# A recommendation tower on eight cores: the second partial round of the first dense layer at steps 21 and 22, and the last block turned at step 23

## What was changed

The two halves of the second round are placed behind the transforms of steps 21 and 22 (24 and 26 before). Block 9 is turned at the start of step 23, its first step of use (22 before). The assertion is loosened from "later than" to "not earlier than" the step that ends the round's last tile. The waits are derived from the tables: `turn(9)` now also waits until both halves of the second round are kept, since they use `x_ps` ahead of it.

```diff
-TURN_STEP = {n: FIRST[n] - (n == 9) for n in range(1, BLOCKS)}
+TURN_STEP = {n: FIRST[n] for n in range(1, BLOCKS)}
...
-ROUND_STEPS = {(0, 0): 14, (0, 1): 16, (1, 0): 24, (1, 1): 26}
+ROUND_STEPS = {(0, 0): 14, (0, 1): 16, (1, 0): 21, (1, 1): 22}
 ROUND_AT = {step: key for key, step in ROUND_STEPS.items()}
 for (r, half), step in ROUND_STEPS.items():
-    assert TILE_STEP[ROUNDS[r][-1]] < step
+    assert TILE_STEP[ROUNDS[r][-1]] <= step
```

## The computation

```python
e = jnp.stack([tbl_f[ids[:, f]] for f in range(40)], axis=1)        # 2048 x 40 x 32
iidx, jidx = jnp.triu_indices(40, k=1)
z = jnp.einsum('bpd,pde,bpe->bp', e[:, iidx], bilinear_matrices, e[:, jidx])
h = jnp.concatenate([z, dense_ctx], axis=1)                         # 2048 x 796
h = jnp.maximum(h @ W_top1 + b_top1, 0.0)                           # 512
h = jnp.maximum(h @ W_top2 + b_top2, 0.0)                           # 256
y = h @ W_top3
```

## Baseline

| what | before |
| --- | --- |
| time, median of 3 runs (lowest to highest) | 184.15 us (183.70 to 184.29) |
| the profiled execution's own time | 185.79 us |
| span of its slowest core (core 6) | 184.0 us |
| spans of the other cores | 180.3 to 181.9 us |
| TensorE busy in the span | 112.8 us (61%) |
| VectorE busy in the span | 71.0 us (39%) |
| GpSimd busy (the gathers' issue) | 60.7 us (33%) |
| granted TensorE clock on core 6, 130 to 140 us | 1.00 |
| granted clock, 140 to 147.2 us | 0.59 |
| granted clock, 147.2 to 152 us | 0.54 |
| granted clock, 152 us to the end | 1.00 |

### Its profile

The page is one execution under the profiler, slowest core; times in us unless marked ns, Lnnn a source line. Parts: engine busy times, 40 slices in busy tenths (PEclk is TensorE's granted clock), DMA queues, the critical chain, the costliest instruction groups (busy, mean ns, idle before and its releaser), DMA issues.

```text
span 184.0 us, 2406 instructions; the slowest of 8 cores (180.3 to 184.0 us)
## 1 busy us (share of the span) xinstructions
PE 112.8 (61%) x1034; PEld 66.4 (36%) x1034; DVE 71.0 (39%) x68; ACT 14.8 (8%) x31; POOL 60.7 (33%) x68
## 2 busy tenths in 40 slices
PE   6599400760480088239609802999782098999985
PEld 4586100330150043114305401756341044655772
DVE  2716600040270057217505900464788008674200
ACT  2400000000000000000000000102000000101042
POOL 2122214455543444545445255544444400000000
PEclk9879975576579559855965995799998559999999
DMA  5899993000000000000000000000000000000000
GB/s 55 207 349 276 311 323 110 11 7 7 11 7 10 8 11 7 7 11 13 7 11 7 11 7 7 11 12 7 11 10 4 11 0 0 4 0 4 0 0 0
DMA packets 6252, 8.57 MB, mean 47 GB/s; under 512 B 1857, under 2 KB 3666, under 8 KB 6242
## 3 DMA queue, kind: packets, MB, share of 16 engines
q1 hardware_dynamic: 4018, 7.36, 13.9%
q0 software_dynamic: 2048, 1.05, 3.6%
q10 hardware_dynamic: 176, 0.01, 0.1%
HBM read 8.42 MB, written 0.00 MB: 46 GB/s over the span
## 4 chain that ended last, share of the span: by engine, by line
DMA 51%; POOL 16%; issue 15%; PE 13%; DVE 2%; POOLq 1%; ACT 1%
DMA E<-in_tbl,idx 50%; POOL E L259 16%; PE x_ps L339 3%; PE t_ps L318 2%; DVE prod L500 2%; PE t_ps L407 2%; PE z_ps L330 2%; PE x_ps L346 2%; DMA idx<-in_ids 1%; PE t_ps L339 1%; POOLq L113 1%; PE z_ps L412 1%; PE t_ps L346 1%; PE x_ps L300 0%; ACT X L419 0%
## 5 line engine op out<-in xcount | busy, mean ns | idle before, releaser
L259 POOL DMA_INDIRECT E<-in_tbl,idx x64 | 60.5, 946 | 84.9 <-DMA E<-in_tbl,idx 72.4
L500 DVE TENSOR_TENSOR prod<-t_ps,X 128x1024 f32<-128x1024 f32 x45 | 53.4, 1221 | 90.0 <-ACT X L419 46.5
L318 PE MATMUL t_ps<-X,W 32*128 32x256 f32 x420 | 36.8, 455 | 7.0 <-DVE prod L500 6.5
L300 PE MATMUL x_ps<-ident,E 128*128 128x128 f32 x16 | 5.3, 430 | 57.2 <-DMA E<-in_tbl,idx 57.2
L330 PE MATMUL z_ps<-prod,picks 128*32 128x256 f32 x420 | 35.7, 446 | 0.0
L318 PEld LDWEIGHTS t_ps<-X,W 32*128 32x128 f32 x420 | 23.2, 214 | 23.4 <-issue 11.5
L300 PEld LDWEIGHTS x_ps<-ident,E 128*128 128x128 f32 x16 | 2.2, 196 | 60.4 <-DMA E<-in_tbl,idx 60.0
L330 PEld LDWEIGHTS z_ps<-prod,picks 128*32 128x32 f32 x420 | 12.6, 121 | 17.2 <-issue 10.8
L339 PE MATMUL x_ps<-z,w 128*128 128x256 f32 x48 | 12.9, 418 | 0.5 <-ACT X L419 0.5
L419 ACT ACTIVATE X<-x_ps 128x256 f32<-128x256 f32 x10 | 3.8, 383 | 110.6 <-PE x_ps L300 99.1
L339 PEld LDWEIGHTS x_ps<-z,w 128*128 128x128 f32 x48 | 10.0, 212 | 2.7 <-ACT X L419 0.9
(11 more groups left out here) (34 smaller groups left out, 25.9 us busy)
## 6 DMA issues: line engine op xcount, KB each, us to landing
W<-in_w SPq DMA_DIRECT2D x11, 320.0 KB, 10.5
w<-in_w SPq DMA_DIRECT2D x7, 256.0 KB, 11.4
hot<-in_hot SPq DMA_DIRECT2D x2, 512.0 KB, 8.1
E<-in_tbl,idx POOLq DMA_INDIRECT x64, 2.4
w<-in_w SPq DMA_DIRECT2D x1, 512.0 KB, 13.7
dense<-in_dense SPq DMA_DIRECT2D x1, 128.0 KB, 7.4
spread<-in_spread SPq DMA_DIRECT2D x1, 64.0 KB, 3.4
ident<-in_ident SPq DMA_DIRECT2D x1, 64.0 KB, 9.1
```

What stands on the lines that cost most here:

```text
L259: pool.indirect_dma_start(out=E[:, e, bt, s * EMB:(s + 1) * EMB], out_offset=None, in_=tables[f], in_offset=bass.IndirectOffsetOnAxis(ap=i ...
L300: last = pe.transpose(x_ps[:, 0, bt * P:(bt + 1) * P], E[:, n - HOT, bt, :], ident[:, :])
L318: last = pe.matmul(t_ps[:, bank_of(q, a), h, :], W[rows, g // CHUNK, g % CHUNK * P:(g % CHUNK + 1) * P], X[rows, GROUPS[g][1], :], start=T ...
L500: nc.vector.tensor_tensor(product[:, 2 * part:2 * part + 2, :, :], t_ps[:, slot:slot + 2, :, :], target, ALU.mult).then_inc(multiplied, 1)
```

## On the chip

The edit saved 2.9% of the run time.

| what | before | with the change |
| --- | --- | --- |
| time, median of 3 runs (lowest to highest) | 184.15 us (183.70 to 184.29) | 178.55 us (177.78 to 179.75) |
| ratio to before, 95% interval | | 0.9709 (0.9618 to 0.98) |
| profiled execution's own time | 185.79 us | 178.55 us |
| span of the slowest core | 184.0 us | 176.7 us |
| spans of the other cores | 180.3 to 181.9 us | 172.4 to 176.7 us |

A forecast was written before the change was run, and what follows sets the result against it. TensorE's program order, including its wait for the last gather, was taken as the bound. Core 0 would end 5.5 us earlier (0.9 + 4.6), cores meeting near 175.7; plus 1.8 us gives 177.4 us, range 175.4 to 179.6.

The forecast's parts named there:

- TensorE's program order as the bound: In steps 22 to 27 TensorE's program order sets the end; it waits for the last gather 7.85 us on core 6.
- 8.4 us between the end of step 21 and the turn: Ahead of block 9's turn: two round halves of 2.85 us, step 22 about 2.2, ScalarE's copy 0.60, some waits.
- 27.5 us from the turn to the end: On core 0, block 9's turn starts at 148.1 us and the core ends at 175.6.
- The two hold-ups of VectorE: Behind the turn, VectorE's idle times caused by the second round's halves vanish: 2 x (2.51 - 0.19) = 4.6 us.
- core 6, with the long wait, gain 8.7 us: Core 6: turn at 147.8 us, hardly later; product of step 23 about 4 us earlier; end about 175.3.
- core 0, with a shorter one, 5.5: Core 0: product of step 23 comes 0.9 us earlier, hold-ups save 4.6; it ends 5.5 us earlier, at 175.6.
- the clock would help "a little": Around the filled wait the clock, 0.59 and 0.54 before against 1.00 where TensorE kept working, should help a little.
- meet near 175.7 us: The cores' ends come together near 175.7 us; adding the profiled execution's 1.8 us over its span gives 177.4.
- part of the idle time as overspent on core 0: On core 0 the moved work exceeds the 5.16 us wait, so the turn starts at 148.1 us instead of 144.82.
- the round as nearly free where the gather lands late: On core 6, with its 7.85 us wait, the turn comes at 147.8 us, hardly later than before.

## Looking back

### Why the prediction was right, and where it missed

The main cause: before, the slowest core was one whose last gather landed late, TensorE stood still until then, and from the turn of the last block, which the landing lets go, to the end of the span it took 36.8 us. The change leaves 27.65 us behind that turn, and makes the turn wait for work that TensorE has at hand, up to ScalarE's copy of its sums, instead of the last gather. Shown by taking work away: with the last two gathers left out, the kernel before took 178.67 us instead of 183.47, its late turns came 3.7 us earlier behind the turn of block 8 and the distance behind them stayed, so the landing did set its end; with the same left out of the changed kernel, the turn stayed 16.9 to 17.5 us behind the turn of the block before it (16.9 to 17.7 with all gathers).

The 9.15 us that are gone behind the turn (36.8 less 27.65) come from three parts, read from the runs; they add up to 9.0:

- Step 22's sum and transform, now ahead of the turn: 2.6 us. With the clock up, the kernel before with two gathers fewer took 34.8 us from the turn to the end; with the turn alone put into step 23 it took 32.2.
- The clock: 2.0 us. In the kernel before with two gathers fewer, that distance was 34.8 us on cores where the clock stayed up (granted 1.00 around the turn) and mostly 36.8 on cores where it did not (granted 0.62 to 0.81).
- The two stretches in which half a round held VectorE up: 4.4 us. With the turn in step 23, the wait filled by matmuls whose results are thrown away and the round left in its old steps, the distance was 32.1 us; with the change it is 27.65. The two idle times of VectorE, before the products of steps 25 and 27, shrank by 4.5 us together (2.51 and 2.49 us before, 0.28 and 0.26 after).

Against that stands the price: the turn comes 16.9 to 17.7 us behind that of block 8 instead of 12.7 to 16.4. On the slowest core of before, from the turn of block 8 to the end, the gain is 53.1 - 44.8 = 8.3 us; the slowest cores after, 4 and 6, had turned block 8 1.0 us later (131.90 instead of 130.89), which gives the 7.3 us between the spans, 184.0 and 176.7. The profiled execution of before was 1.6 us above the median of its runs, so the medians differ by 5.6.

Point by point:

- The prediction took TensorE's program order as the bound, with the wait for the gather in it: right. The trace of before has TensorE idle for 7.85 us on core 6 while step 22's sum, whose inputs were there, stood behind the turn. The Trainium skill, "TensorE: Matmul & The Clock Gate", Part 2, step 1, says that matmuls stay in program order and only weight loads are pulled ahead. The trace agrees: no matmul passed the waiting turn in those 7.85 us.
- It put 8.4 us between the end of step 21 and the turn: measured 8.42 on cores 0 and 4. The terms that it names (two halves of 2.85 us, 2.2 for step 22, 0.60 for the copy) add up to 8.5 before any waits; the groups overlap by about a tenth each, which makes up for the waits.
- It gave 27.5 us from the turn to the end (148.1 to 175.6 on core 0): measured 27.65. The two hold-ups of VectorE, put at 4.6 us, measured 4.4. It called the product behind such a hold-up that of step 26; it is that of step 25, and the second is that of step 27, which changes nothing in the sum.
- It let core 6, with the long wait, gain 8.7 us and core 0, with a shorter one, 5.5: from the turn of block 8 to the end, core 6 of before took 53.1 us and core 0 50.2, against 44.8 on core 6 and 44.6 on core 0 after, 8.3 and 5.6 less.
- It said that the clock would help "a little". This was undersized: the low clock cost 2.0 us behind the turn, against 2.6 for step 22's move, and before the change all eight cores ran the turn and the sum behind it slow (0.69 and 1.94 us, 0.41 and 1.07 after). The sum held it unnamed, since it counted the turn, the sum and the transform behind the wait at their full-clock lengths. The granted clock was 0.54 behind the idle wait before and is 1.00 behind the filled one. The Trainium skill, "TensorE: Matmul & The Clock Gate", Part 1, "What's actually happening", has the throttled clock as the default that activity lifts; the trace agrees, with those two numbers.
- The step that missed is that the cores would "meet near 175.7 us", which gave 177.4 us. They end between 172.4 and 176.7. With the gather out of the way, each core ends 44.6 to 45.4 us behind its own turn of block 8, and those turns stand between 127.82 and 131.90 us. The two cores on which the forecast was worked out, 6 and 0, had both turned block 8 near 130.9 us before, so that their sums met; the others had done so between 127.5 and 130.7, which the forecast leaves out. The 1.0 us by which the slowest cores were later is most of the 1.15 us between the forecast and the time. How late the latest of these turns comes differs between executions (three runs of the changed kernel took 177.78 to 179.75 us), so that the forecast came this near is in part luck.
- It counted part of the idle time as overspent on core 0, and the round as nearly free where the gather lands late. Both hold: with the second round left out of the changed kernel, a core with an early gather took 40.1 us from the turn of block 8 to the end, 4.5 less than with it, about what the round's hold-ups had cost in its old place (4.4); a late core took 44.7 us, as with the round. The time without the round was 175.77 us, 2.8 us less by the medians; since the intervals overlap and the slowest cores' distances agree, that this is the price of the round is not shown.

Neither half of the change does this alone. With the turn alone put into step 23 the kernel took 179.78 us, with the round alone in steps 21 and 22 it took 181.41. By the times alone the first of these is not clear of the full change, as their intervals overlap; the rows of the cores tell them apart. In both, cores with an early gather ended about as early as in the full change (44.7 to 45.3 us behind the turn of block 8; 44.6 to 45.4 with both), but late cores still waited and ended up to 50 us behind it, and the slowest core is the time.

What stays open: why the turn of block 8 itself varies by 4 us between cores. The trace of the changed kernel shows one step: every core waited 5.8 to 7.9 us for the gather of block 7, and the two slowest cores turned that block last (at 113.69 and 112.74 us, the others between 109.77 and 111.62). The turn of block 7 on core 4:

```profile
113.69 0.69 PE L300 MATMUL x_ps<-ident,E 128*128 128x128 f32 x2 [7.92 <-DMA E<-in_tbl,idx]
```

On that core the chain of work that ended last leaves the gathers there, so its end still hangs on a gather, an earlier one. Why that lands late is not shown.

### What to carry to other kernels

Where an engine that works in program order waits for a transfer whose landing varies between cores, look for later work of the same engine whose inputs are there already, and set it ahead of the wait: the gain falls on the slowest core, which is the time. Count it on a late and on an early core apart; on an early one the moved work merely changes its place. Once the wait is covered, look for the next thing that differs between the cores, since the end now follows that.

### What the runs showed of the hardware

The same turn of two matmuls took 0.69 us behind waits of 3.17, 3.75, 4.16 and 4.80 us, and 0.44 behind waits of 1.01 and 1.02 us. Behind the long waits the next sum took 1.9 instead of 1.07 us, and the next transform about 2.1 instead of 1.15. Waits between these went either way: the turn took 0.44 us behind waits of 1.67 and 2.27 us and 0.69 behind waits of 1.72 and 1.96, and behind one of 1.10 us it took 0.44 but the next sum 1.72.

A long wait thus cost 2 to 3 us more than its own length: from the turn to the end, cores with one took 36.8 us where others of the same execution took 34.8 (the kernel before with two gathers fewer; granted clock 0.62 against 1.00 from 137 to 146 us), and 35.6 where others took 32.5 (the round alone moved). Work that only fills the wait saves that: with matmuls whose results were thrown away in its place, the turn took 0.38 and the sum 1.07 us.
